# A graph network with edge histograms: where two by-products of the adjacency build are made

## The diff under test

Two things are moved. First, the low-digit one-hot of every histogram group is made by ScalarE instead of VectorE: eight `Abs` activations of 128 columns (distance of the digit from each number) and one `Relu` over all 1024. Second, 42 of the 204 record groups are made during the second to the eighth of the histogram loop's stretches of 96 tiles: TensorE and ScalarE do one group every 32 tiles, and GpSimd issues two record scatters in each of 168 batches, between the batch's last accumulating DMA and the wait for it. The other 162 groups are spread evenly over all 150 parts of the convolutions, the fifth part of a duo included. The attention weights `w5` that the record groups need are computed before the loop instead of between its halves.

```diff
--- before.py
+++ after.py
@@ -72,7 +72,7 @@
 BITS = 32
 THR = float(BITS - 2)
 LATER = 1.0 / 64
-PER_DUO = 7
+G_PUT = 42
 PUT_LOOPS = TRIOS // 4
 HALF = 8
 H_LOOP = 4 * TRIO // 4
@@ -335,6 +335,8 @@
         d_attr = [sem(f"d_attr{q}") for q in range(2)]
         d_tab = sem("d_tab")
         v_oh = sem("v_oh")
+        a_far = sem("a_far")
+        a_oh = sem("a_oh")
         p_hist = sem("p_hist")
         p_hist_end = sem("p_hist_end")
         v_hist = sem("v_hist")
@@ -436,12 +438,11 @@
                                        skip_runtime_bounds_check_because="the chip packed bucket numbers below NH")
                     for p in range(PAIRS)]
 
-        def conv_groups(k, duo):
-
-            first = PER_DUO * (k * DUOS + duo)
-            return range(first, min(first + PER_DUO, GROUPS))
-
-        assert PER_DUO * 5 * DUOS >= GROUPS
+        def conv_groups(k, duo, part):
+
+            at = (k * DUOS + duo) * PART + part
+            upto = lambda n: G_PUT + n * (GROUPS - G_PUT) // (5 * DUOS * PART)
+            return range(upto(at), upto(at + 1))
 
         block = ctx.enter_context(nc.Block())
 
@@ -472,17 +473,17 @@
             load_rows(0, 1, 1)
             sp.wait_ge(v_pen, 1)
             sp.dma_start(pen_row, pen_sb.rearrange("o g h a -> o (g h a)")).then_inc(d_pen, 16)
+            sp.wait_ge(v_w5, 1)
+            sp.dma_start(w5_rows.rearrange("(o h) f -> o (h f)", o=1), w5[0:1].rearrange("o h f -> o (h f)")).then_inc(d_w5, 16)
+            sp.wait_ge(d_w5, 16)
+            for hd in range(HEADS):
+                sp.dma_start(w_ew[D + 1:KA, hd:hd + 1], w5_rows[hd].rearrange("(f o) -> f o", o=1)).then_inc(d_w5, 16)
             with sp.Fori(1, TRIOS // 2) as i:
                 for r in range(2):
                     hold(sp, v_bits, i * 2 + (r - 1))
                     load_rows(i, r, r)
             sp.wait_ge(v_bits, TRIOS - 1)
             load_rows(TRIOS // 2, 0, 0)
-            sp.wait_ge(v_w5, 1)
-            sp.dma_start(w5_rows.rearrange("(o h) f -> o (h f)", o=1), w5[0:1].rearrange("o h f -> o (h f)")).then_inc(d_w5, 16)
-            sp.wait_ge(d_w5, 16)
-            for hd in range(HEADS):
-                sp.dma_start(w_ew[D + 1:KA, hd:hd + 1], w5_rows[hd].rearrange("(f o) -> f o", o=1)).then_inc(d_w5, 16)
             sp.wait_ge(p_put, BATCHES + 12)
             sp.wait_ge(v_put, TRIOS)
 
@@ -604,7 +605,7 @@
                 for u in range(U):
                     record(q, u)
 
-            def batch(i, b):
+            def batch(i, b, between=True):
                 if b % 3 == 0:
                     hold(pool, v_put, i * 8 + (b // 3 + 1))
                 for t in range(W):
@@ -612,17 +613,24 @@
                     nc.gpsimd.indirect_dma_start(
                         counts, bass.IndirectOffsetOnAxis(put_at[:, b // 3 % 4, c:c + 1], 0), put_n[:, b // 3 % 4, c:c + 1], None,
                         compute_op=ALU.add).then_inc(d_put, 16)
+                if between:
+                    if b % 4 == 0:
+                        hold(pool, a_ring, i * 6 + (b // 4 - 5))
+                    for u in range(b % 4 * 2, b % 4 * 2 + 2):
+                        record(b // 4 % 2, u)
                 pool.wait_ge(d_put, i * (24 * W * 16) + (b + 1) * W * 16)
                 pool.sem_inc(p_put, 1)
 
             pool.wait_ge(s_blank, 16 * (NBS + 1))
-            with pool.Fori(0, BATCHES // 24) as i:
+            for b in range(24):
+                batch(0, b, between=False)
+            pool.wait_ge(s_filled, 16)
+            with pool.Fori(1, BATCHES // 24) as i:
                 for b in range(24):
                     batch(i, b)
             for b in range(12):
-                batch(BATCHES // 24, b)
-            pool.wait_ge(s_filled, 16)
-            with pool.Fori(0, GROUPS // 2) as i:
+                batch(BATCHES // 24, b, between=False)
+            with pool.Fori(G_PUT // 2, GROUPS // 2) as i:
                 for q in range(2):
                     group(i * 2 + q, q)
             for q in range(2):
@@ -726,8 +734,24 @@
                 hold(act, d_scat[q], pair * (16 * U))
                 fill_record(pair, q, more)
 
+            def low_digits(key, column, number, q):
+                act.wait_ge(p_hist, number + 1)
+                for u in range(U):
+                    last = act.activation(bh_lo[:, q, u, :], iota_lo[:], ACT.Abs, bias=lo_f[key][:, bass.ds(column + u, 1)], scale=-1.0)
+                last.then_inc(a_far, 1)
+                act.wait_ge(a_far, number + 1)
+                act.activation(bh_lo[:, q], bh_lo[:, q], ACT.Relu, bias=1.0, scale=-1.0).then_inc(a_oh, 1)
+
+            def digits_of(key, i, first, m):
+                low_digits(key, i * (H_LOOP * U) + (first + m) * U, i * H_LOOP + (key * GROUPS + first + m), m % 2)
+
+            def digits_between():
+                for n in range(H_REST):
+                    low_digits(0, (GROUPS - H_REST + n) * U, GROUPS - H_REST + n, n % 2)
+                for n in range(H_REST):
+                    low_digits(1, n * U, GROUPS + n, n % 2)
+
             def fill_start():
-                act.wait_ge(v_pos, 1)
                 act.wait_ge(s_filled, 16)
                 act.wait_ge(v_ones, 1)
                 act.sem_inc(a_pre, 2)
@@ -745,18 +769,36 @@
                         act.wait_ge(n_mm, NCH * ev + c - 1)
                     act.copy(dst[0:rows, c % 2, 0:n * P], bank[c % 2][0:rows, 0:n * P]).then_inc(n_cp, 1)
 
+            def digits_and_records(key, i, first, fresh=False):
+                for m in range(2 * H_LOOP):
+                    low_digits(key, i * (2 * H_LOOP * U) + (first + m) * U, i * (2 * H_LOOP) + (key * GROUPS + first + m), m % 2)
+                    if m % 8 == 7:
+                        g = m // 8
+                        if fresh and g < 2:
+                            fill_record(0, g)
+                        else:
+                            next_record(i * 3 + (g // 2 - 3), g % 2)
+
+            act.wait_ge(v_pos, 1)
+            with act.Fori(0, 2) as i:
+                for m in range(H_LOOP):
+                    digits_of(0, i, 0, m)
+            fill_start()
+            digits_and_records(0, 1, 0, fresh=True)
+            with act.Fori(2, HALF // 2) as i:
+                digits_and_records(0, i, 0)
+            digits_between()
             root(0)
             root(1)
             node_copies(0, 0, hT, D)
-            fill_start()
+            with act.Fori(HALF // 2, HALF) as i:
+                digits_and_records(1, i, H_REST - HALF * H_LOOP)
 
             def outputs(k):
                 fn = ACT.Identity if k in (2, 4) else ACT.Relu
                 for n in range(DUOS):
-                    for g in conv_groups(k, n):
-                        if g < 2:
-                            fill_record(0, g)
-                        else:
+                    for part in range(PART):
+                        for g in conv_groups(k, n, part):
                             next_record(g // 2, g % 2, more=g + 2 < GROUPS)
                     act.wait_ge(e_scaled, k * (DUOS + 1) + n + 1)
                     cols = out_t[:, n * ND:(n + 1) * ND]
@@ -899,6 +941,7 @@
 
             def hist_group(number, q):
                 pe.wait_ge(v_oh, number + 1)
+                pe.wait_ge(a_oh, number + 1)
                 for u in range(U):
                     last = mm(bank[6][:, 0:NH], bh_lo[:, q, u, :], bh_hi[:, q, u, :], start=False, stop=False)
                 last.then_inc(p_hist, 1)
@@ -974,7 +1017,7 @@
                         if part < PART - 1:
                             for n in range(2):
                                 last[n].then_inc(e_part, 1)
-                            for g in conv_groups(k, duo)[part * PER_DUO // (PART - 1):(part + 1) * PER_DUO // (PART - 1)]:
+                            for g in conv_groups(k, duo, part):
                                 edge_terms(g // 2, g % 2)
                     for j in range(ND // P):
                         for n in range(2):
@@ -982,6 +1025,8 @@
                                          start=False, stop=j == ND // P - 1)
                     for n in range(2):
                         last[n].then_inc(e_part, 1)
+                    for g in conv_groups(k, duo, PART - 1):
+                        edge_terms(g // 2, g % 2)
                 pe.wait_ge(e_scaled, k * (DUOS + 1) + DUOS - 1)
                 sums = bank[6][0:D, 0:P]
                 for n, (half, s0, cells) in enumerate(TAILS):
@@ -1036,13 +1081,25 @@
                         if n % 4 == 3 and first is not None:
                             hist_group(i * H_LOOP + (first + n // 4), n // 4 % 2)
 
-                return stretch
+                def two_stretches(i, first):
+                    for n in range(8 * TRIO):
+                        tile(i * 2, n)
+                        if n % 4 == 3:
+                            hist_group(i * (2 * H_LOOP) + (first + n // 4), n // 4 % 2)
+                        if n % 32 == 31:
```

(43 more changed lines are left out.)

## The computation

```python
edge_index = jnp.stack([src, dst])
h = jnp.maximum(_layernorm(x), 0.0)
x = x + L0(h)            # three GCN convolutions
h = jnp.maximum(_layernorm(x), 0.0)
x = x + L1(h)            # two GCN convolutions
h = jnp.maximum(_layernorm(x), 0.0)
x = x + L2(h, edge_attr_64)   # two message passes with an MLP on every edge, segment mean
h = jnp.maximum(_layernorm(x), 0.0)
x = x + L3(h, edge_attr_5)    # attention: softmax over the edges of a node
# a GCN convolution, self loops added:
deg = segment_sum(ones, dst); norm = rsqrt(deg)[src] * rsqrt(deg)[dst]
out = segment_sum((h @ W)[src] * norm[:, None], dst) + b
```

## The kernel as it stood

| what | value |
| --- | --- |
| time, median of 3 | 17172.26 us (17150.56 to 17177.65) |
| the profiled execution's own time | 17201.65 us |
| its span | 17199.9 us |
| PE busy, whole span | 9571.2 us (56%) |
| DVE busy, whole span | 7537.0 us (44%) |
| ACT busy, whole span | 2379.9 us (14%) |
| POOL busy, whole span | 9634.1 us (56%) |
| first adjacency batch starts | 592 us |
| last adjacency batch lands, first convolution load starts | 4357 to 4360 us |
| the last convolution's last transposed sum is added | 7811 us |
| POOL waits for VectorE's addresses (L1373), all | 731.3 us in 18 waits, longest 591.8 |
| DVE waits for TensorE's tile (L1352) | 570.2 us in 325 waits |
| 4400 to 7700 us: PE busy, granted clock, DMA share | 2310.03 us of 3300, 0.74, 0.79 |
| 4400 to 6400 us: PE waits for ACT's copies / for `adj` | 364.3 / 179.8 us on L897 / L972 |
| 4400 to 6400 us: one record scatter on POOL, and the idle time before it that nothing explains | 972 ns, 299 us in all of 1000 |
| read-back of the keys (DMA), from the last tail load to its landing | 7786 to 7934 us |

### Its profile

One profiled execution on the slowest core, in us unless ns is written; L12 is line 12 of the kernel. 1 busy time (PEld: TensorE's weight loads), 2 busy tenths in 40 slices (PEclk: granted clock), 3 DMA queues, 4 the chain that ended last, 5 costly groups with the idle time before them and its releaser, 6 DMA issues.

```text
span 17199.9 us, 170266 instructions
## 1 busy us (share of the span) xinstructions
PE 9571.2 (56%) x40895; PEld 6453.5 (38%) x40896; DVE 7537.0 (44%) x17524; ACT 2379.9 (14%) x4882; POOL 9634.1 (56%) x8465
## 2 busy tenths in 40 slices
PE   0455555556577767764555555655555545555555
PEld 0111111111233333333555555455555544445444
DVE  8877777777000000001333333333323346667666
ACT  0000000000111111111222222222222212222221
POOL 0377767777444444452566656355665656666663
PEclk9999999999777777775555555555555555555555
DMA  9822212222778777788222223222222354444444
GB/s 385 314 7 7 7 7 7 6 7 5 268 278 296 282 276 268 280 295 82 82 85 82 86 82 83 50 84 82 85 82 83 83 94 128 132 132 133 133 131 97
DMA packets 1482871, 2194.89 MB, mean 128 GB/s; under 512 B 882955, under 2 KB 926027, under 8 KB 1454669
## 3 DMA queue, kind: packets, MB, share of 16 engines
q1 hardware_dynamic: 907628, 1490.52, 27.2%
q0 software_dynamic: 453120, 343.50, 12.9%
q10 hardware_dynamic: 121698, 356.43, 5.6%
HBM read 1771.19 MB, written 419.98 MB: 127 GB/s over the span
## 4 chain that ended last, share of the span: by engine, by line
another core or an unknown queue 34%; issue 19%; DVE 15%; PE 12%; DMA 8%; POOL 6%; DVEq 5%; SPq 1%; ACT 0%; ACTq 0%; POOLq 0%
POOL adj L612 6%; DMA arena<-adj 3%; PE same L1029 2%; PE bank L972 2%; DVE onehot L1355 2%; DVEq L434 2%; DMA adj<-put_n,put_at 2%; DVE arena L1304 2%; DVE onehot_t L1499 2%; DVE acc L1509 2%; DMA hs<-b_row 1%; DVEq L1509 1%; PE same L1179 1%; DVE arena L1287 1%
## 5 line engine op out<-in xcount | busy, mean ns | idle before, releaser
L638 POOL DMA_INDIRECT gat<-q_table,ring_i x3456 | 3388.0, 980 | 2712.1 <-DVE ring_i L1478 1722.3
L612 POOL DMA_INDIRECT adj<-put_n,put_at x1632 | 2647.6, 1622 | 1703.8 <-DVE put_at L1373 731.3
L1114 PE MATMUL bank<-onehot_t,onehot 128*128 128x64 f32 x6912 | 1574.7, 423 | 2586.4 <-DVE acc L1509 2515.9
L646 POOL DMA_INDIRECT arena<-h_table,ring_i x1728 | 2009.2, 1163 | 1196.8 <-DVE ring_i L1580 671.4
L598 POOL DMA_INDIRECT rec_src<-pay,ring_i x1632 | 1585.7, 972 | 1791.8 <-ACTq L721 1302.6
L1114 PEld LDWEIGHTS bank<-onehot_t,onehot 128*128 128x128 f32 x6912 | 1516.2, 332 | 2640.9 <-DVE acc L1509 2569.0
L1029 PE MATMUL same<-onehot 32*128 32x512 f16 x3264 | 1678.9, 615 | 652.8 <-DVE onehot L1344 379.8
L972 PE MATMUL bank<-arena,hs 128*64 128x512 f32 x5880 | 1590.4, 695 | 477.8 <-DMA arena<-adj 429.3
L1482 DVE TENSOR_TENSOR onehot<-iota_lo,keep 128x1024 f32<-128x1024 f32 x432 | 529.3, 1225 | 2914.0 <-remote 2642.7
L1104 PE MATMUL bank<-hs,arena 128*128 x6912 | 1570.1, 420 | 100.2 <-ACT arena L811 50.6
L1104 PEld LDWEIGHTS bank<-hs,arena 128*128 128x128 f32 x6912 | 1530.0, 333 | 88.3 <-issue 87.6
(11 more groups left out here) (275 smaller groups left out, 12943.7 us busy)
## 6 DMA issues: line engine op xcount, KB each, us to landing
arena<-adj SPq DMA_DIRECT2D x300, 2560.0 KB
arena<-rec_src SPq DMA_DIRECT2D x432, 552.0 KB
adj<-hs ACTq DMA_DIRECT2D x25, 6656.0 KB, 46.3
rec_src<-pay ACTq DMA_DIRECT2D x1, 119232.0 KB, 330.8
arena<-lo_row SPq DMA_DIRECT2D x432, 256.0 KB
hs<-b_row SPq DMA_DIRECT2D x108, 1024.0 KB
acc<-b_row SPq DMA_DIRECT2D x108, 1024.0 KB
gat<-q_table,ring_i POOLq DMA_INDIRECT x3456
```

The source lines that it names most:

```text
L612: nc.gpsimd.indirect_dma_start(counts, bass.IndirectOffsetOnAxis(put_at[:, b // 3 % 4, c:c + 1], 0), put_n[:, b // 3 % 4, c:c + 1], None, ...
L638: nc.gpsimd.indirect_dma_start(gat4[n][:, u, :], None, q_table[k], bass.IndirectOffsetOnAxis(ring_i[:, n, u:u + 1], 0)).then_inc(l_gat[n], 16)
L646: nc.gpsimd.indirect_dma_start(gat8[n][:, u, :], None, h_table, bass.IndirectOffsetOnAxis(ring_i[:, n, u:u + 1], 0)).then_inc(t_gat[n], 16)
L1114: last = mm(bank[6 + n % 2][:, u // 2 * D:(u // 2 + 1) * D], onehot[:, n % 2, u, :], msg[n % 2][:, u, :], start=u % 2 == 0, stop=u % 2 == 1)
```

## Measured

The edit saved 4.8% of the run time.

The changed kernel takes 16354.54 us (median of 8, 16320.47 to 16383.5) against 17171.11 us before: ratio 0.9524, 95% interval 0.9514 to 0.9535, or 817 us less. The forecast was 16890 us with a range of 16770 to 17010. The direction was right, the size far too small.

What follows compares the result with a forecast made beforehand. GpSimd was taken to bound the adjacency stage, TensorE's own work and ScalarE's copies the convolutions more than loads. Terms: 17172 - 10 (stage) - 269 (fewer groups) - 20 (spread) + 15 (read-back) = 16888 us; predicted 16890, range 16770 to 17010.

Steps and rivals of the forecast that it cites:

- the price of fewer groups in the old placement: Convolutions: six record groups cost a duo 38.4 us, 6.4 each, so taking out 42 groups gives 269 us.
- the even spread at 20 us: Convolutions: spreading groups puts work into the fifth part, where TensorE used to wait for the load; 20 us gained.
- the one-hots shorten nothing directly: Adjacency stage, bound by GpSimd: taking 1.22 us per histogram group from VectorE only lets it run further ahead over the pause.
- two record scatters in each of 168 batches at 17 to 50 us: Adjacency stage: two scatters of about 1.27 us fit the 3.0 us wait, costing 0.1 to 0.3 us a batch.
- The stage in all: Adjacency stage, 592 to 4357 us: 10 us less in sum, within 70 either way.
- The reading of the pause: Between the adjacency halves: VectorE's lead covers part of GpSimd's 139 us of waiting, less because GpSimd needs TensorE's records.
- the read-back of the keys 15 us later: After the convolutions: the last group comes at the very end, so the read-back awaiting its scatter starts about 15 us later.

## Afterwards

### Why the prediction was wrong

**What gave the time.** The main cause is in the convolutions, 729 us of 862 between the profiled spans: two groups of records seldom come together in one part of a duo (a duo is two 512-column blocks of a convolution, in five parts). Two groups made GpSimd issue 16 record scatters in a row, and until 2.6 to 3.0 us after the end of that run ScalarE, SyncE and VectorE did not go on, though TensorE's work that they waited for had been recorded about 8 us earlier. Three such stops a duo were about 24 us of its 109. There were 87 pairs in the convolutions before, and a stop behind every one; the changed kernel has 12. Both halves of the change take part in this. With all 204 groups spread and nothing else changed, 54 pairs were left and the convolutions took 3110.9 us instead of 3448.8; with 42 groups moved and the rest laid out as before, 69 pairs were left and they took 3200.3; with both, 12 pairs and 2719.4. Spreading thus gave 10.2 us for a pair less in the first case and 8.4 in the second. At the lower price the 75 pairs fewer come to 633 of the 729 us, which leaves 96 us, 2.3 a group, for the 42 groups themselves (an estimate from these four times). With four scatters a group instead of eight, nothing else changed, a duo took mostly 82 us; with 40-byte records in place of 552 it stayed at 109; with four scatters and four memsets on GpSimd in place of the others, mostly 82 to 86. TensorE's granted clock over the convolutions rose from 0.75 to 0.81, but its multiplications with `adj` took 1590 us in both kernels, so nothing was gained there; the record multiplications, some of which come right behind the stops, fell from 641 to 403 us with 42 groups fewer. The DMA engines were 95% busy in the convolutions of the changed kernel, 80% before.

**Right: the price of fewer groups in the old placement.** The forecast took 38.4 us for six groups from the last two duos of before, 6.4 each, 269 us for 42. The price of a pair was inside this figure: what left with these groups was six whole duos' worth of groups, 18 pairs among them. With the 42 groups moved and the others laid seven to a duo as before, the convolutions took 248 us less.

**Wrong: the even spread at 20 us.** This is the step that failed. The forecast priced a group at its average of 6.4 us, wherever it stands, and the even spread at the idle fifth part of a duo alone. The price is no average: a duo without groups takes 65 to 72 us, one with five, each in its own part, 79, one with six 88, one with seven spread out 98, and one with seven in pairs 109. Spreading all 204 groups and changing nothing else made the kernel 301 us faster (16899.3 against 17200.7); on top of the 42 moved groups the spread took another 481 us out of the convolutions. The sign was in the trace of before: TensorE waited 364 us for ScalarE's copies in 2000 us, and ScalarE 268 us for something that the profile calls remote. The forecast counted the first as the cost of ScalarE's copies and did not ask what ScalarE waited for.

**Wrong: the one-hots shorten nothing directly.** The forecast had it that GpSimd bounds the adjacency stage, so that taking the low-digit one-hots from VectorE only helps at the pause between its halves. GpSimd did bound the stage, and the gain at the pause was seen in kind: its waits for VectorE after the first one fell from 139 to 39 us when the one-hots alone were moved to ScalarE. But its scatters got shorter too. In that run the kernel took 16978.8 against 17200.7 us, 222 less; the stage gave 201, 107 of them waits for VectorE and 96 of them 1632 scatters at 1564 instead of 1622 ns. In before, from 1000 to 2000 us, 52 of the 78 scatters over 1.6 us start while a low-digit one-hot runs on VectorE, and each is longer by what the one-hot has left, less 0.13 us. The forecast took the 1.62 us of a scatter as fixed, though most single scatters in the trace of before took 1.55.

**Wrong in size: two record scatters in each of 168 batches at 17 to 50 us.** They were to fit into the wait for the batch's landing, at 0.1 to 0.3 us a batch. Against the kernel with the one-hots alone moved, the stage of the changed kernel is 127 us longer, 0.76 us for each of 168 batches. The two scatters and their gaps take 452 us in all, 2.7 a batch; the wait for landing gives back 320 (435 to 115 us), 1.9 a batch. The forecast took the 3.02 us of landing in the chain of waits as lying behind the last scatter; it begins with that scatter's start and holds its own 1.55. From the last scatter's end to the next one's start there are only 2.2 to 2.3 us, and 0.3 of them stand between any two scatters, so 1.9 were there to be filled.

**The stage in all.** It came out 74 us shorter where 10 were forecast, inside the 70 us either way that the forecast allowed: 201 from the one-hots less 127 for the records. Two misses of opposite sign stand behind this, so the nearness is luck. The reading of the pause was right: no wait for a record stopped GpSimd there for long (4 us in all).

**Not seen: the read-back of the keys 15 us later.** It did not start later against the end of the convolutions: 125 us from the last tail sum to the first use of the keys, 130 before. The last group is paid in the tail, 33 us from the last duo's sum to the tail's instead of 19.

**What stays open.** How a run of scatters holds back TensorE's signals; and 59 us behind the convolutions, where no code differs. That stretch varied from 9337 to 9421 us over six kernels with one execution each. It was 9337 to 9370 us in the three whose one-hots ScalarE made and 9395 to 9421 in the three where VectorE made them; most of the difference lies in the gathers of the last layer (3024 to 3057 us from the first to the last, against 3086 to 3092). Whether that is an effect of the one-hots or chance, no run here shows; it is not counted as one.

### What to carry to other kernels

Before you price a piece of work by its average, look whether it comes singly or in pairs: compare stretches with different numbers of it, and lay it out evenly before you remove any. When several engines go on at the same moment and the profile names no releaser, look for a third engine whose burst has just ended; here it was GpSimd's scatters, and with half as many a group the stops were gone. And an instruction whose duration has two values in the trace is held by something: find what ran beside the long ones.

### What the runs showed of the hardware that was not expected

- A run of 16 indirect scatters on GpSimd (20.1 us) went with stops of other engines that ended 2.6 to 3.0 us after it, in all 87 cases in the convolutions of before; with 40-byte rows in place of 552 a duo took the same 109.1 us. The kernels with half as many scatters a group showed none. Behind one run of eight in the changed kernel VectorE went on 3.1 us after TensorE's end instead of about 8.
- An indirect scatter of GpSimd that starts while VectorE runs a two-input one-hot takes longer by what the one-hot has left, less 0.12 to 0.13 us (0.59 us against 0.72, and so in all 52 long ones from 1000 to 2000 us); under the shorter high-digit one-hot 31 of 40 scatters did not.
- Behind a stop of 8.01 us TensorE's granted clock was 0.50, and eight multiplications of 130 columns took 2.10 us; before it, at 1.00, they took 1.16.
- Two more scatters in the wait for an accumulating batch cost 0.76 us a batch, not their own 2.7.
